# Where the operands of the fp32r products lie in SBUF: first attention and first MLP of a two-layer token network

## The edit

Only allocations are added, resized or moved; every instruction stays. Distances here are the address of the activation tile less that of the weight tile, modulo 512 bytes, in one partition, and follow from the sizes of the tiles.

| product | activation tile, weight tile | before | after |
|---|---|---|---|
| q, k, v of attention 0 | pair, w_parts | 0 | 320 |
| projection of attention 0 | a0_o, a0_wp | 0 | 320 |
| up of MLP 0, even groups | pair, w_parts | 0 | 320 |
| up of MLP 0, odd groups | m0_h, w_parts | 128 | 320 |
| down of MLP 0 | m0_u, w_parts | 128 | 320 |
| q, k, v of attention 1 | a1_h, wqk1 or w_parts | 256 | 256 |
| projection of attention 1 | a1_o, w_parts | 320 | 320 |
| up and down of the experts | e_h, e_u, e_w | 0 | 0 |

320 is 192 bytes short of 512. The parts of the weights and activations that a matmul takes begin at multiples of 512 bytes within their tiles. `w_parts`, `X` and all behind them (but the tiles of attention 0 and MLP 0 named here) keep their addresses.

```diff
@@ class MlpStart
-        small = m.sb("m0_small", [P, P])
+        small = m.sb("m0_small", [P, 64])
         self.b1 = small[:, 0:MC]
-        self.st = small[:, 32:32 + 6 * GT].rearrange("p (k n) -> p k n", k=GT)
-        self.mv = small[:, 64:64 + 2 * GT].rearrange("p (k n) -> p k n", k=GT)
-        self.veps = small[:, 80:80 + GT]
-        self.rstd = small[:, 96:96 + GT]
+        self.st = small[:, 8:8 + 6 * GT].rearrange("p (k n) -> p k n", k=GT)
+        self.mv = small[:, 32:32 + 2 * GT].rearrange("p (k n) -> p k n", k=GT)
+        self.veps = small[:, 40:40 + GT]
+        self.rstd = small[:, 48:48 + GT]
@@ attention0_phase
         xhat = [m.sb(f"a0_xhat{q}", [P, D]) for q in range(2)]
-        st = m.sb("a0_st", [P, 6])
-        veps = m.sb("a0_veps", [P, 1])
-        mv = [m.sb(f"a0_mv{q}", [P, 2]) for q in range(2)]
-        rstd = [m.sb(f"a0_rstd{q}", [P, 1]) for q in range(2)]
...
         o_hi, o_lo = (m.sb("a0_o_" + n, [P, DC, P], F32R) for n in ("hi", "lo"))
+        st = m.sb("a0_st", [P, 6])
+        veps = m.sb("a0_veps", [P, 1])
+        mv = [m.sb(f"a0_mv{q}", [P, 2]) for q in range(2)]
+        rstd = [m.sb(f"a0_rstd{q}", [P, 1]) for q in range(2)]
         wp_hi, wp_lo = (m.sb("a0_wp_" + n, [P, DC, D], F32R) for n in ("hi", "lo"))
@@ mlp0_phase
+        m.sb("m0_apart", [P, 48])
         b2 = m.sb("m0_b2", [P, D])
@@ program
+            g.mlp = MlpStart(m0)
+            m0.sb("pair_apart", [P, 16])
             g.pair_hi, g.pair_lo = (m0.sb("pair_" + n, [P, DC * GTOK], F32R) for n in ("hi", "lo"))
-            g.mlp = MlpStart(m0)
+            m0.sb("tokens_apart", [P, 48])
             g.X = m0.sb("X", [P, NT, D])
```

## What the kernel has to compute

```python
# layer 0, conditioned on c (128x256): six vectors per sequence from one product
mod = silu(c) @ ada_w.T + ada_b        # shift/scale/gate for attention and MLP
h = modulate(layernorm(x), shift_msa, scale_msa)
x = x + gate_msa * attention(h)        # 16 heads of 16, qkv and proj with biases
h = modulate(layernorm(x), shift_mlp, scale_mlp)
x = x + gate_mlp * (gelu(h @ fc1.T + b1) @ fc2.T + b2)      # 256 -> 1024 -> 256
# layer 1
x = x + attention(layernorm(x) + shift) # 16 heads of 64, q and k normalised
# 8 experts, each takes its 1024 best tokens of 8192; 256 -> 1024 -> 256 each
x[idx] += weight * (gelu(ln(x[idx]) @ w1.T + b1) @ w2.T + b2)
```

## Where the time went without the edit

| what | before |
|---|---|
| time, median of 3 runs | 2480.53 us |
| time of the profiled execution | 2483.42 us |
| its span | 2481.6 us |
| mean granted TensorE clock | 0.964 of full speed |
| PE busy | 2349.0 us, 95% |
| PEld busy | 2077.4 us, 84% |
| DVE busy | 1906.0 us, 77% |
| ACT busy | 1552.9 us, 63% |
| POOL busy | 1038.9 us, 42% |
| DMA | 89.21 MB, mean 36 GB/s |

### One profiled run, no edit

The page is one execution under the profiler, slowest core; times in us unless marked ns, Lnnn a source line. Parts: engine busy times, 40 slices in busy tenths (PEclk is TensorE's granted clock), DMA queues, the critical chain, the costliest instruction groups (busy, mean ns, idle before and its releaser), DMA issues. The chain is left out here.

```text
span 2481.6 us, 67114 instructions
## 1 busy us (share of the span) xinstructions
PE 2349.0 (95%) x24912; PEld 2077.4 (84%) x24912; DVE 1906.0 (77%) x3763; ACT 1552.9 (63%) x2982; POOL 1038.9 (42%) x939
## 2 busy tenths in 40 slices
PE   7999999999999899999999999999999727999997
PEld 5888888799999788888888888888888626999996
DVE  6999999776666688888888888888888686666663
ACT  5888888766666465656556565655656454556553
POOL 4888888400000143434434344343434203445543
PEclk8999999999999899999999999999999856999998
DMA  4111110110110100000000000000000122333423
GB/s 142 39 38 42 38 39 27 49 33 21 32 32 21 37 14 16 15 17 13 17 13 17 17 13 17 13 17 13 17 17 13 36 38 70 91 92 84 96 50 34
DMA packets 78720, 89.21 MB, mean 36 GB/s; under 512 B 18480, under 2 KB 72496, under 8 KB 76080
## 3 DMA queue, kind: packets, MB, share of 16 engines
q1 hardware_dynamic: 66352, 71.10, 9.2%
q0 software_dynamic: 12288, 17.05, 4.2%
HBM read 62.42 MB, written 25.69 MB: 36 GB/s over the span
## 5 line engine op out<-in xcount | busy, mean ns | idle before, releaser
L1275 POOL TENSOR_TENSOR a_rq<-a_vq,minus_half 128x8 f32<-128x8 f32 x256 | 417.6, 1641 | 97.9 <-DVE a_vq L1299 97.9
L1222 ACT ACTIVATE a_sq<-a_bqk 128x512 f32<-128x512 f32 x256 | 152.8, 597 | 351.3 <-PE a_bqk L126 351.3
L1270 POOL TENSOR_TENSOR a_rstd<-a_veps,minus_half 128x1 f32<-128x1 f32 x63 | 34.8, 552 | 580.4 <-DVE a_veps L1346 580.4
L124 PE MATMUL a_bqk<-wqk_hi,a_h_lo 128*128 128x512 f32 x512 | 207.6, 405 | 3.5 <-DVE a_h_lo L1315 3.5
L126 PE MATMUL a_bqk<-wqk_hi,a_h_hi 128*128 128x512 f32 x512 | 201.2, 393 | 0.0
L125 PE MATMUL a_bqk<-wqk_lo,a_h_hi 128*128 128x512 f32 x512 | 201.0, 393 | 0.0
L1291 DVE TENSOR_TENSOR a_qk<-a_bqk,a_rq 128x512 f32<-128x512 f32 x256 | 175.9, 687 | 29.8 <-POOL a_rq L1275 29.7
L1899 ACT ACTIVATE e_u<-e_bu,e_b 128x512 f32<-128x512 f32 x128 | 88.3, 690 | 157.1 <-PE e_bu L126 155.2
L2041 DVE TENSOR_TENSOR e_u_lo<-e_u,e_u_hi 128x512 fp32r<-128x512 f32 x128 | 88.9, 695 | 127.1 <-ACT e_u_hi L1904 126.4
L1207 ACT COPY a_vs<-a_ba 64x512 f32<-64x512 f32 x256 | 148.8, 581 | 53.6 <-PE a_ba L126 48.9
L1283 DVE TENSOR_REDUCE a_ss<-a_sq 128x8 f32<-128x512 f32 x256 | 173.7, 679 | 2.7 <-ACT a_sq L1222 1.0
(11 more groups left out here) (329 smaller groups left out, 8057.0 us busy)
## 6 DMA issues: line engine op xcount, KB each, us to landing
a_qk<-gates_of_rows SPq DMA_DIRECT2D x32, 256.0 KB, 4.3
tokens<-a_xs SPq DMA_DIRECT2D x64, 128.0 KB, 1.7
out<-a_xs SPq DMA_DIRECT2D x64, 128.0 KB, 1.7
e_w<-in_fc1s SPq DMA_DIRECT2D x8, 1024.0 KB, 5.0
e_w<-in_fc2s SPq DMA_DIRECT2D x8, 1024.0 KB, 4.8
a_gate<-gates_of_rows SPq DMA_DIRECT2D x122, 64.0 KB, 2.5
X<-in_x SPq DMA_DIRECT2D x56, 128.0 KB, 2.1
wst<-in_qkv_w SPq DMA_DIRECT2D x16, 128.0 KB, 2.5
```

Of the source, the lines that this page charges most:

```text
L124: tensor.matmul(to, w_lo, x_hi, start=start, stop=False)
L1222: nc.scalar.activation(sq[:, n * BK:(n + 1) * BK], b_qk[:, n * BK:(n + 1) * BK], ACT.Square).then_inc(s["sq"], 1)
L1275: nc.gpsimd.tensor_tensor(rq[:, 8 * n:8 * n + 8], vq[:, 8 * n:8 * n + 8], g.mhalf[:, 0:8], ALU.pow).then_inc(s["rq"], 1)
```

## Measured

Change in run time: -0.25%.

| what | before | after |
|---|---|---|
| time, median of 9 runs each | 2480.39 us (2479.09 to 2481.22) | 2473.69 us (2468.57 to 2476.71) |
| ratio | | 0.9975, 95% interval 0.9966 to 0.9983 |
| span of the profiled execution | 2481.6 us | 2471.6 us |
| PE busy | 2349.0 us | 2339.5 us |

The kernel is 6.7 us faster, 0.25%. The spans of the two profiled executions differ by 10.0 us, which is more than the kernels do: TensorE ran at the lower of its two clock levels (1.2 GHz, a granted clock of 0.5) for 20.5 us near the start of the execution before, not in the one after, and the 7th tile's projection began at 101.8 and 98.8 us.

The account below looks back on a forecast made before the run. TensorE was taken to bound both stages. Savings of 3.1 us (down), 3.1 (up), 5.8 (q, k, v) and 0.8 (projection) made 12.8 us, about half counted: 6.5 us less, 2474 us, range 2463 to 2481.5 us.

Parts of the forecast that it names:

- TensorE bounds both stages, so each nanosecond counts.: Attention 0 and MLP 0: TensorE busy 60.00 of 60 us, others at most 54.54; every nanosecond saved moves the end.
- The kernel before shows what the new distance is worth, by the one product that already had it, the projection of attention 1 with 281 ns.: Attention 1's projection, at 320, shows 281 ns against 283 to 288 elsewhere; all products at the faster rows save 12.8 us.
- The down product was put at 2 ns less: MLP 0: 1536 down matmuls at 2 ns less each, 3.1 us.
- The projection of attention 0 was put at 2 ns: Attention 0: 384 projection matmuls at 2 ns less each, 0.8 us.
- The up product was put at 4 ns: MLP 0: 768 up matmuls at about 4 ns less each, 3.1 us.
- The q, k, v products were put at 5 ns: Attention 0: 1152 q, k, v matmuls at 5 ns less each, 5.8 us.
- Half of it discounted, because the rows differ in what the other engines do.: Both stages: VectorE, ScalarE and GpSimd are busiest in attention 0, so about half of 12.8 us counted, 6.5 us.
- The strongest way to a slower end: that moving activations suit the distance badly.: q, k and up at 320: 1536 matmuls 4 ns slower, 6.1 us, 2487 us; slower by over 0.2% given 0.05.

## Looking back

### Why the prediction was right, and where its terms were not

2474 us was forecast and 2473.7 measured. **The main cause is the distance, modulo 512 bytes, between the SBUF addresses of the activation and the weight operand of the fp32r matmuls.** From 128 to 320 bytes the down product of MLP 0 went from 119.8 to 115.4 ns from start to start, at full clock, and the stage from 375.5 to 368.6 us. With 192 bytes ahead of the MLP 0 tiles alone, which changes the distance of the down product and of half of the up product, the kernel took 2473.6 us instead of 2480.4; with both operands moved by the same 192 bytes, so that the distance stayed, the down product kept 283 to 286 ns and the kernel took 2484.7 us, 4.3 more than before for a reason that stays open; and with the distance changed from 0 to 320 in the experts alone, a stage that the change leaves as it is, the kernel took 2472.3 us.

- *TensorE bounds both stages, so each nanosecond counts.* Right. In 60 us of MLP 0 it is busy for 60.00 us before and after, and passes 401 instead of 391 matmuls.
- *The kernel before shows what the new distance is worth, by the one product that already had it, the projection of attention 1 with 281 ns.* The idea was right, the sizes came from rows that mix places in a group, waits and clock levels: in that projection's groups of twelve the last steps were already 113.3 ns each, the pace that down reached, and its mean hid it. The down product was put at 2 ns less and measured 4.4 (119.8 to 115.4 ns from start to start), 6.8 us in place of 3.1. The projection of attention 0 was put at 2 ns and measured 4.4, 1.7 us in place of 0.8. The up product was put at 4 ns and measured 2.2, 1.7 us in place of 3.1: two of its three matmuls are faster, the third is the same or slower. The q, k, v products were put at 5 ns and measured 1.3, 1.5 us in place of 5.8; their 288 ns before was no sign of a bad distance, as in the steady stretch they stood at 283 to 284. The errors cancel, which was luck: 11.6 us of pace against 12.8 forecast.
- *Half of it discounted, because the rows differ in what the other engines do.* This is the step that failed, and that its number, 6.5 us, fits the 6.7 measured is luck. Where the clock is full nearly all the pace reaches the stages: 2.9 us in attention 0 and 8.4 us in MLP 0 (375.5 to 367.1). The medians show 6.7 us, twice. Part of the difference is in the records: one execution of the changed kernel spent 17.1 us at the lower clock level where attention 0 ends, another none, and they differ by 3.6 us. The mean granted clock of each execution points the same way. Of twenty executions of the changed kernel, the five at 0.968 or more took 2467.9 to 2472.4 us (median 2468.6), the twelve at 0.965 or less 2471.0 to 2476.7 (median 2474.9). Of 41 of the kernel before, the 17 at 0.968 or more had a median of 2478.9 us and the 22 at 0.965 one of 2480.5. So the two kernels are 10.3 us apart at the higher mean clock, near what the stages gained, and 5.6 at the lower. Why the changed kernel loses more by the clock than the one before is not settled; two traces alone show where it does.
- *The strongest way to a slower end: that moving activations suit the distance badly.* It has a grain of truth: with the experts at 320 one of the three matmuls of their up product went from 390 to 394 ns, but the three together gain (395, 395 and 390 to 389, 392 and 394 ns).

What collides at the old distances is argued, not shown. The Trainium skill says in "TensorE: Matmul & The Clock Gate", in the section "Step-by-step: what each phase is for", that TensorE has two separate read ports into SBUF, for the moving operand and for the weight load, and that loading the next weights takes no read bandwidth from the running matmul. By that rule the change would have done nothing, 2480.4 us; the runs disagree, since the pace depends on how the two addresses stand to each other. The weight loads' own records do not change, 188 to 189 ns in MLP 0 before and after, so what is lost shows only in the distance between starts. Collisions with what VectorE and ScalarE read and write are an unlikely rival: each was busy for about 40 of 60 us in MLP 0 after the change, and still the last six steps of all 104 dozens of down matmuls were 113.3 ns each. But every pad moved tiles of these engines too, and no run moved theirs alone.

Of the distances, 0, 128, 256 and 320 bytes were seen and no others. The first three are multiples of 128 and 320 is not, so that the pace repeats with 512 bytes, and not with 128 or 256, is a way to state the distance and not shown.

Nor is a product's own distance the whole cause. With the pad ahead of the MLP 0 tiles alone, down matmuls behind an up product still at distance 0 settled at 117.8 ns a step and those behind one at 320 at 113.3, with the same operands at the same addresses.

### What to carry to other kernels

Where TensorE is the bound and every matmul loads new weights, the addresses of the two operands are worth a look: 320 bytes of padding in the experts brought 8.2 us and 192 bytes in MLP 0 brought 6.8 us, and in the traces the stages became 2.1% and 1.5% shorter (377.8 to 369.8 and 375.5 to 370.0 us). Treat neighbouring products together, since a slow one also slowed the next. Test it by moving one operand and then both, and read the distance between starts in a stretch at full clock; means over whole stages mix in waits and clock levels and gave terms wrong by a factor of about two to four here. A gain of 0.3% is about as large as what a stretch at the lower clock level costs one execution, so compare many executions, or stage with stage.

### What the runs showed of the hardware

- 256-column fp32r matmuls of the down products, with a weight load each, pass on average at 119.8 ns with operand distance 128, at 119.5 with 0 (experts) and at 115.4 with 320 (MLP 0 and experts); 512-column ones at 230 to 233 ns with 0 or 128 in MLP 0 (at 228 to 233 in the experts with 0), and at 226.6, 229.1 and 231.2 with 320. At distance 256, v of attention 1 passes at 227 ns per 512 columns on all three lines, but q and k of the same stage, also at 256, between 227 and 235 by their place in the group. So 128 is no better than 0 for down, and the third matmul of the up product gains nothing at 320.
- The three matmuls of a product need not gain alike: in the projection of attention 0 both lines without a wait ahead fell to 113.3 ns, in v of the same stage, whose weights also move and whose activations also stand, only from 120 to 118 and 119. What else distinguishes them was not tried.
- In the last six steps of a dozen the pace settles: 120.0 ns in the down product of the experts at 0, 113.3 at 320 in down of MLP 0, down of the experts and, in the kernel before, the projection of attention 1. The mean of 115.4 comes from the first matmuls of each dozen. At 320 but behind a product at distance 0 it settles at 117.8.
- In all traces TensorE's clock fell to half behind MLP 0 (13.7 us), around the routing (some 120 us in two stretches) and at the end (15 to 17 us). At the start it did so for between 0 and 20.5 us, and at the end of attention 0 for 17.1 us in one execution and not at all in another of the same kernel, where TensorE had been busy for 27.33 of the 35 us up to 462 us.
